# Two half-size score buffers in the attention loop of a four-stage kernel

## The chip, the cores and the metric

The kernel runs on 8 cores of one Trainium2 chip, one sequence of 4096 tokens on each; the cores don't talk to each other. The time is that of the slowest core, in microseconds (us) of the device. A core has a tensor engine (PE, whose weight loads the profile lists as PEld), a vector engine (DVE), a scalar engine (ACT), GpSimd (POOL) and a sync engine (SP) that issues transfers. Each engine takes its instructions in the order in which the program was written for it, and they meet through semaphores.

## The reference

Two layers of an attention part and a feed-forward part, each as x + layernorm(part(layernorm(x))). The change touches the first attention, with 16 heads of 64 columns:

```python
q = hidden_states @ Wq + bq          # k and v likewise; (8, 4096, 1024)
q = q * cos_pos + _rotate_half_interleaved(q) * sin_pos    # k likewise
scores = jnp.einsum('bhqd,bhkd->bhqk', q, k) / jnp.sqrt(HD)
probs = jax.nn.softmax(scores, axis=-1)
ctx = jnp.einsum('bhqk,bhkd->bhqd', probs, v)
```

Behind it come a low-rank GELU network, an attention built on Fourier transforms with a running sum over the sequence, and a gated network of three cycles.

## The kernel before

One program runs the four parts one after another. The first is `build_l0_attn`. It normalises the input and writes it out transposed in bf16 (`xnq`), computes V for all heads into `vw` (each head's 64 columns followed by a column of ones, so 65), and then goes over 8 pairs of heads. For a pair it loads the columns of the weights, computes Q and K of both heads (`qt` and `kt_`: head A on partitions 0 to 63, head B on 64 to 127), rotates them on the vector engine, and then goes over 8 blocks of 512 queries. That makes 64 blocks.

A block is a loop of 16 steps (`kc2`). A step takes 256 keys, two slices of 128 (`sub`). Its parts, with the lines of the kernel before:
- four score products (L1816), for each slice head A and head B, on the upper and lower half of the array (`tile_position`), into `ps_sc`, four accumulator banks of 512 columns;
- one exponential on ACT (L1820) over all 2048 columns into `pt` (bf16), scaled by 0.125;
- four context products (L1839) of `vw` with `pt`, accumulating over the 32 slices of a block: head A in `ps_cxA`, head B in `ps_cxB`. Row 65 gathers the sum of the exponentials.

The first score product of a step waits for the last exponential (`s_ac`) and for the rotation (`s_dv`), the exponential for the step's last score product (`s_mm`), the first context product for the exponential. After 16 steps PE waits until its products are done (`fence`, L126 and L127), the vector engine copies both sums to `cstage` (L1844), PE transposes them (L1854), the vector engine divides (L1862 to L1868) and SP stores 512 x 128 values to `ctxd`.

The order of the work is that of the Python loops: `emit` (L109) appends an instruction to its engine's list, its waits ahead of it (L115). No scheduler moves anything. The V projection (L1668) borrows two of the four banks of `ps_sc` in turn; ACT adds the bias from there (L1672).

Of the other parts the prediction speaks once: the first layer of the feed-forward network (L463), where pairs of products alternate with activations.

Of the kernel before, what the change touches and what calls it, by code (L numbers as in the profile page):

```python
# [8 lines left out]
F32 = mybir.dt.float32  # L9
BF16 = mybir.dt.bfloat16  # L10
AF = mybir.ActivationFunctionType
# [7 lines left out]
TB = 512  # L19
# [1500 lines left out]
def build_l0_attn(p, com, x_ap, y_ap, w, xnq_dram, ctx_dram, pref="t0"):  # L1520
# [5 lines left out]
    s_dv = p.sem(pref + "_dv")  # L1526
    s_ac = p.sem(pref + "_ac")
    s_mm = p.sem(pref + "_mm")
# [4 lines left out]
    def dvc(fn, wait=(), inc=s_dv):  # L1533
        p.emit("vector", fn, wait=list(wait) + [(s_dv, p.cnt(s_dv))], inc=inc)

    tring = TRing(p, pref)
    ps_sc = p.ps(pref + "_sc", [128, 2048], F32)
    ps_cxA = p.ps(pref + "_cxA", [128, 512], F32)
    ps_cxB = p.ps(pref + "_cxB", [128, 512], F32)

# [2 lines left out]
                                                 F32, side="right"))  # L1543
# [21 lines left out]
    HW_ = 65  # L1565

    with p.scope():
# [4 lines left out]
        for g in range(8):  # L1572
            gb = g % 2
            for t in range(TPB):
                gi = g * TPB + t
                wl = []
                if g >= 2:
# [3 lines left out]
                       wait=wl, inc=s_ld[gb], inck=16)  # L1581
            ldv = p.cnt(s_ld[gb])
            for t in range(TPB):
# [4 lines left out]
                       wait=[(s_ld[gb], ldv)], inc=s_dv)  # L1588
                p.emit("scalar", lambda E, x=xt, c=L.stats_q[:, gi:gi + 1]:
                       E.activation(sqdum[:], x, AF.Square, accum_out=c),  # L1590
                       wait=[(s_ld[gb], ldv), (s_ac, p.cnt(s_ac))], inc=s_ac)
# [6 lines left out]
            for t in range(TPB):  # L1598
# [4 lines left out]
                    wait=[(s_dv, finv)])  # L1603
            apply_done = p.fence("vector", s_dv)
            for c in range(8):
# [3 lines left out]
                if c == 0 and g >= 2:  # L1609
# [9 lines left out]
                   wait=[(s_dv, grp_apply[g])], inc=s_xw[gb], inck=16)  # L1619
# [5 lines left out]
    with p.scope():  # L1625
        blk = [p.sb(pref + f"_blk{i}", [128, 8 * TB], BF16) for i in range(2)]
        vw = p.sb(pref + "_vw", [128, 32 * 16 * HW_], BF16)
# [3 lines left out]
                                                    F32, side="right"))  # L1631
# [3 lines left out]
        for k in range(8):  # L1635
            bpar = k % 2
            wait = [(s_wcv, base_cv + k - 1)] if k >= 2 else [(s_wcv, base_cv)]
            p.emit("sync", lambda E, d=stg[:, bpar * D:(bpar + 1) * D],
                   sr=w["wv"][k * 128:(k + 1) * 128, :]: E.dma_start(d, sr),
                   wait=wait, inc=s_wl2[bpar], inck=16)  # L1640
            p.emit("vector", lambda E, d=wvb[:, k * D:(k + 1) * D],
                   sr=stg[:, bpar * D:(bpar + 1) * D]: E.tensor_copy(d, sr),
                   wait=[(s_wl2[bpar], p.cnt(s_wl2[bpar]))], inc=s_wcv)
# [5 lines left out]
        for tb in range(8):  # L1649
            gb = tb % 2  # L1650
            wl = [(s_mm, vt_mm[0])] if tb >= 2 else []
            p.emit("sync", lambda E, gb=gb, tb=tb: E.dma_start(
                blk[gb].ap().rearrange("q (c w) -> q c w", w=TB),
                xnq_dram[:, :, tb * TB:(tb + 1) * TB].rearrange(
                    "c q w -> q c w")),
                   wait=wl, inc=s_xq[gb], inck=16)
            ldq = p.cnt(s_xq[gb])
            for dc_ in range(8):
                psm = ps_sc[:, (dc_ % 2) * 512:(dc_ % 2) * 512 + 512]
                for c in range(8):  # L1660
                    wl = []
                    if c == 0:
                        wl = [(s_xq[gb], ldq), (s_ac, vtc_ac[0])]
                    p.emit("tensor", lambda E, o=psm,
                           l=wvb[:, c * D + dc_ * 128:c * D + (dc_ + 1) * 128],
                           r=blk[gb][:, c * TB:(c + 1) * TB],
                           st=(c == 0), sp=(c == 7):
                           E.matmul(o, l, r, start=st, stop=sp),  # L1668
                           wait=wl, inc=s_mm)
                gv = p.fence("tensor", s_mm)  # L1670
                p.emit("scalar", lambda E, psm=psm, dc_=dc_:
                       E.activation(vtc[:], psm, AF.Identity,  # L1672
                                    bias=bvc[:, dc_:dc_ + 1]),
                       wait=[(s_mm, gv), (s_ac, p.cnt(s_ac))], inc=s_ac)
                vtc_ac[0] = p.fence("scalar", s_ac)
                for t4 in range(4):
                    i, bank, freev = tring.next()
                    p.emit("tensor", lambda E, bank=bank, t4=t4:
                           E.transpose(bank[:, 0:128],
                                       vtc[:, t4 * 128:(t4 + 1) * 128],  # L1680
                                       com.ident_f[:]),
                           wait=[(s_ac, vtc_ac[0]), (s_dv, freev)], inc=s_mm)
                    gv2 = p.fence("tensor", s_mm)
                    kt = tb * 4 + t4
                    p.emit("vector", lambda E, kt=kt, dc_=dc_, bank=bank:
                           E.tensor_copy(  # L1686
                               vw.ap().rearrange("q (t h e) -> q t h e",
                                                 h=16, e=HW_)
                               [:, kt, dc_ * 2:dc_ * 2 + 2, 0:64],
                               bank[:, 0:128].rearrange("q (h e) -> q h e",  # L1690
                                                        e=64)),
                           wait=[(s_mm, gv2), (s_dv, p.cnt(s_dv))], inc=s_dv)
                    tring.free[i] = p.cnt(s_dv)
            vt_mm[0] = p.cnt(s_mm)
# [10 lines left out]
        for j, (key, dst) in enumerate((("rope_c", ropeC), ("rope_s", ropeS))):  # L1705
            wl = [] if j == 0 else [(s_wcv, p.cnt(s_wcv))]
# [4 lines left out]
                   inc=s_wcv)  # L1711
# [6 lines left out]
        qt = p.sb(pref + "_qt", [128, S], BF16)  # L1718
        kt_ = p.sb(pref + "_kt", [128, S], BF16)
        swb = p.sb(pref + "_swb", [128, S], BF16)  # L1720
        pt = p.sb(pref + "_pt", [128, 2048], BF16)
# [5 lines left out]
        last_exp = [0]  # L1727
        last_ctev = [0]
        last_projmm = [vt_mm[0]]
        last_ctx_st = [0]  # L1730
        rope_dv = [0]

        for pair in range(8):
            base_cv = p.cnt(s_wcv)
            for j, (wkey, dst) in enumerate((("wq", wqp), ("wk", wkp))):
                for k in range(8):
                    bpar = k % 2
                    idx = j * 8 + k
                    wait = [(s_wcv, base_cv + idx - 1)] if idx >= 2 else \
# [11 lines left out]
                           wait=[(s_wl2[bpar], p.cnt(s_wl2[bpar])),  # L1751
                                 (s_mm, last_projmm[0]),
                                 (s_dv, p.cnt(s_dv))], inc=s_wcv)
            wpair_done = p.fence("vector", s_wcv)
            qk_ev = {}
            for tb in range(8):
                gb = tb % 2
                wl = [(s_mm, qk_ev.get(("mm", tb - 2), last_projmm[0]))]
# [4 lines left out]
                       wait=wl, inc=s_xq[gb], inck=16)  # L1763
                ldq = p.cnt(s_xq[gb])
                for j, (wsb_, dst, bcl) in enumerate(((wqp, qt, bqc),
                                                      (wkp, kt_, bkc))):
                    pr = tring.banks[j]
                    for c in range(8):
                        wl = []
                        if c == 0:  # L1770
# [4 lines left out]
                               l=wsb_[:, c * 128:(c + 1) * 128],  # L1775
                               r=blk[gb][:, c * TB:(c + 1) * TB],
# [19 lines left out]
                dvc(lambda E, dst=dst: E.tensor_add(dst[:], dst[:], swb[:]))  # L1796
            rope_dv[0] = p.fence("vector", s_dv)

            for qb in range(8):
                for kc2 in range(16):  # L1800
                    for sub in range(2):
                        kc = kc2 * 2 + sub
                        for hh, base in enumerate((0, 64)):
                            wl = []
                            if hh == 0 and sub == 0:
                                wl = [(s_ac, last_exp[0]),
                                      (s_dv, rope_dv[0])]
                            p.emit("tensor", lambda E,
                                   o=ps_sc[:, hh * 1024 + sub * 512:
                                           hh * 1024 + (sub + 1) * 512],  # L1810
                                   l=kt_[base:base + 64,
                                         kc * 128:(kc + 1) * 128],
                                   r=qt[base:base + 64,
                                        qb * TB:(qb + 1) * TB],
                                   tp=(base, 0):
                                   E.matmul(o, l, r, start=True, stop=True,  # L1816
                                            tile_position=tp),
                                   wait=wl, inc=s_mm)
                    gv = p.cnt(s_mm)
                    p.emit("scalar", lambda E: E.activation(  # L1820
                        pt[:], ps_sc[:, 0:2048], AF.Exp, scale=0.125),
                           wait=[(s_mm, gv), (s_ac, p.cnt(s_ac))], inc=s_ac)
                    last_exp[0] = p.cnt(s_ac)
                    for sub in range(2):
                        kc = kc2 * 2 + sub
                        for hh, ps_cx in enumerate((ps_cxA, ps_cxB)):
                            h = pair * 2 + hh
                            wl = []
                            if hh == 0 and sub == 0:
                                wl = [(s_ac, last_exp[0])]  # L1830
                                if kc2 == 0:
                                    wl.append((s_dv, last_ctev[0]))
                            p.emit("tensor", lambda E, o=ps_cx[0:65, 0:TB],
                                   l=vw[:, kc * 1040 + h * HW_:
                                        kc * 1040 + (h + 1) * HW_],
                                   r=pt[:, hh * 1024 + sub * 512:
                                        hh * 1024 + (sub + 1) * 512],
                                   st=(kc == 0), sp=(kc == 31):
                                   E.matmul(o, l, r, start=st, stop=sp),  # L1839
                                   wait=wl, inc=s_mm)  # L1840
                pv_gv = p.fence("tensor", s_mm)
                for hh, ps_cx in enumerate((ps_cxA, ps_cxB)):
                    p.emit("vector", lambda E, hh=hh, ps_cx=ps_cx:
# [46 lines left out]
    for g in range(8):  # L1890
        gb = g % 2
        for t in range(TPB):
            gi = g * TPB + t
            wl = []
# [264 lines left out]
```

How the kernel before makes its waits and increments, by code:

```python
        def f(E, pairs=pairs, fn=fn, hinc=hinc, inck=inck):  # L113
            for h, v in pairs:
                E.wait_ge(h, v)
            ins = fn(E)
            if hinc is not None:
                ins.then_inc(hinc, inck)
# [15 lines left out]
            def f(E, h=h, t=tgt, e=e):  # L134
                if e in ("vector", "scalar", "gpsimd"):
                    E.drain()
                E.nop().then_inc(h, 1)
                E.wait_ge(h, t)
```

## Time and profile before

| | |
|---|---|
| median of 3 runs | 13,221.6 us (13,191.0 to 13,229.4) |
| the profiled execution, its own time | 13,238.4 us |
| its span, on the slowest core (core 6) | 13,236.9 us; the other cores 13,164.3 to 13,197.4 |
| PE, busy share of the span | 45%, 19,160 products |
| PE weight loads | 14% |
| ACT | 24%, 2665 instructions |
| DVE | 24%, 4975 instructions |
| DMA engines, first queue | 8.3% |
| mean granted clock of PE, core 6 | 0.616 |

The granted clock is a share of 2.4 GHz; its two levels are 1.00 (2.4 GHz) and 0.50 (1.2 GHz). Busy shares are means over stages with different limits. Products are pipelined, so their times overlap: the spacing of their starts tells more than the time of one.

### The profile page before, as it was taken

The numbers are of one execution on the slowest core, as the hardware profiler recorded it, in microseconds if no ns is written. First come the engines' busy times: TensorE is split into PE (matmuls) and PEld (weight loads), VectorE is DVE, ScalarE is ACT, GpSimd is POOL, SyncE is SP. The second block draws the span as 40 slices with busy tenths as digits, with TensorE's granted clock in tenths as the row PEclk, the third lists the DMA queues.
The fourth block names the chain that finished last, engine by engine and source line by source line (L and its number), as shares of the span: only waits on it lengthen the run. The fifth ranks groups of instructions, "written<-read, shape, count | busy, mean of one in ns | idle before, by whom it ended". The sixth has DMA issues, their size and how long they took to land.

```text
span 13236.9 us, 72812 instructions; the slowest of 8 cores (13164.3 to 13236.9 us)
## 1 busy us (share of the span) xinstructions
PE 5922.2 (45%) x19160; PEld 1899.2 (14%) x19160; DVE 3124.7 (24%) x4975; ACT 3183.0 (24%) x2665; POOL 28.6 (0%) x10
## 2 busy tenths in 40 slices
PE   2554545455454554545454056543322331444454
PEld 1111111111111111111111021111111110112121
DVE  3111010100101001010100332324454444133334
ACT  1003323233232323323233122201222221022221
POOL 0000000000000000000000000000000000000000
PEclk9665555555555555555555556676666665777776
DMA  2010010100101010010100410020000002100000
GB/s 80 26 45 9 4 30 3 31 4 3 31 4 31 3 32 3 3 31 3 31 4 16 162 37 36 32 70 24 15 13 13 19 13 79 70 13 26 13 26 13
DMA packets 209989, 364.50 MB, mean 28 GB/s; under 512 B 13123, under 2 KB 150469, under 8 KB 209103
## 3 DMA queue, kind: packets, MB, share of 16 engines
q1 hardware_dynamic: 209616, 359.83, 8.3%
q8 instruction: 196, 3.21, 0.1%
q14 instruction: 177, 1.45, 0.0%
HBM read 267.51 MB, written 92.27 MB: 27 GB/s over the span
## 4 chain that ended last, share of the span: by engine, by line
PE 22%; issue 20%; ACT 19%; DVE 15%; DMA 7%; PEld 7%; PEldq 7%; DVEq 1%; SPq 1%; ACTq 1%; POOLq 0%
ACT t_pt L1820 15%; PE t_sc L1816 8%; PE t_cxA L1839 7%; PE t_cxB L1839 6%; PEldq L126 5%; DMA t_blk<-xnq 2%; DMA g_xg<-sc 1%; PEldq L115 1%; DVE g_outT L983 1%; DVE g_twscr L978 1%; DMA t_cg<-ctxd 1%; DVE t_ctout L1868 1%; PEld g_pb L913 1%; PEld g_pa L913 1%; DVE t_cstage L1844 1%
## 5 line engine op out<-in xcount | busy, mean ns | idle before, releaser
L1820 ACT ACTIVATE t_pt<-t_sc 128x2048 bf16<-128x2048 f32 x1024 | 1922.1, 1877 | 4289.7 <-PE t_sc L1816 4289.7
L1839 PE MATMUL t_cxA<-t_pt,t_vw 128*65 128x512 bf16 x2048 | 1224.5, 598 | 2268.9 <-ACT t_pt L1820 2268.9
L1839 PE MATMUL t_cxB<-t_pt,t_vw 128*65 128x512 bf16 x2048 | 1248.5, 610 | 0.0
L1844 DVE COPY t_cstage<-t_cxA 65x512 f32<-65x512 f32 x64 | 44.0, 687 | 5028.2 <-PEq L127 5028.2
L1816 PE MATMUL t_sc<-t_qt,t_kt 64*128 64x512 bf16 x4096 | 1042.3, 608 | 234.9 <-DVEq L127 210.6
L1839 PEld LDWEIGHTS t_cxA<-t_pt,t_vw 128*65 128x65 bf16 x2048 | 309.2, 151 | 3387.6 <-issue 3377.2
L1240 PE MATMUL a_pa<-a_xnT,a_Aq 128*128 128x512 bf16 x256 | 74.1, 441 | 693.6 <-DVEq L127 682.8
L1839 PEld LDWEIGHTS t_cxB<-t_pt,t_vw 128*65 128x65 bf16 x2048 | 333.2, 163 | 238.4 <-issue 228.1
L913 PE MATMUL g_pa<-g_outB,g_w 128*128 128x512 bf16 x768 | 220.7, 439 | 295.9 <-DVEq L127 271.9
L463 PE MATMUL f_ph<-f_ptb,f_v 128*128 128x512 bf16 x512 | 247.9, 584 | 101.1 <-issue 76.2
L1778 PE MATMUL t_ptr<-t_blk,t_wqp 128*128 128x512 bf16 x512 | 138.0, 418 | 320.1 <-DMA t_blk<-xnq 297.1
L1816 PEld LDWEIGHTS t_sc<-t_qt,t_kt 64*128 64x128 bf16 x4096 | 135.4, 106 | 986.9 <-issue 986.9
L1668 PE MATMUL t_sc<-t_blk,t_wvb 128*128 128x512 bf16 x512 | 222.9, 614 | 118.1 <-DMA t_blk<-xnq 92.9
L1416 PE MATMUL a_pa<-a_xnT,a_dinv 128*128 128x512 bf16 x256 | 73.0, 437 | 404.0 <-DVEq L127 393.1
L1854 PE MATMUL t_ptr<-c_ident_f,t_cstage 65*128 65x65 f32 x512 | 115.4, 328 | 276.8 <-DVEq L127 140.5
L942 DVE TENSOR_SCALAR g_trow<-g_trow,g_scr 1x512 f32<-1x512 f32 x24 | 11.4, 474 | 855.0 <-ACTq L127 855.0
L468 ACT ACTIVATE f_htb<-f_ph,f_b1c 128x512 bf16<-128x512 f32 x256 | 176.0, 688 | 153.5 <-PEq L127 151.7
L913 PE MATMUL g_pb<-g_outB,g_w 128*128 128x512 bf16 x768 | 191.7, 395 | 31.4 <-issue 31.4
L206 PE MATMUL f_ptr<-c_ones,f_brow 1*128 1x1 f32 x80 | 17.3, 347 | 384.3 <-POOLq L137 384.3
L1686 DVE CAST t_vw<-t_ptr 128x128 bf16<-128x128 f32 x256 | 75.3, 294 | 480.1 <-PEq L127 480.0
L918 ACT ACT_TABLE_LOAD x24 | 30.8, 1283 | 629.7 <-PEq L127 629.7
L1672 ACT ACTIVATE t_vtc<-t_sc,t_bvc 128x512 f32<-128x512 f32 x64 | 44.0, 687 | 574.2 <-PEq L127 574.2
(343 smaller groups left out, 7113.2 us busy)
## 6 DMA issues: line engine op xcount, KB each, us to landing
t_blk<-xnq SPq DMA_DIRECT2D x72, 1024.0 KB, 5.4
g_xg<-sc SPq DMA_DIRECT2D x96, 512.0 KB, 4.0
t_xga<-x SPq DMA_DIRECT2D x32, 512.0 KB, 9.4
ctxd<-t_ctout SPq DMA_DIRECT2D x64, 256.0 KB, 2.3
t_xgb<-x SPq DMA_DIRECT2D x32, 512.0 KB, 8.5
t_cg<-ctxd SPq DMA_DIRECT2D x32, 512.0 KB, 10.7
sc<-t_xo SPq DMA_DIRECT2D x32, 512.0 KB, 4.3
f_xg<-sc SPq DMA_DIRECT2D x32, 512.0 KB, 6.4
```

The source lines that it names most:

```text
L115: E.wait_ge(h, v)
L126: self.emit(eng, lambda E: E.drain())
L463: E.matmul(o, l, r, start=st, stop=sp),
L468: E.activation(d, s, AF.Gelu_apprx_tanh, bias=bc),
L913: E.matmul(o, l, r, start=st, stop=sp),
L978: sg=sg: E.scalar_tensor_tensor(tw_scr[:], i0, sg, p_cp[:, 0:TB], ALU.mult, ALU.mult),
L1668: E.matmul(o, l, r, start=st, stop=sp),
L1778: E.matmul(o, l, r, start=st, stop=sp),
L1816: E.matmul(o, l, r, start=True, stop=True, tile_position=tp),
L1820: p.emit("scalar", lambda E: E.activation(pt[:], ps_sc[:, 0:2048], AF.Exp, scale=0.125), wait=[(s_mm, gv), (s_ac, p.cnt(s_ac))], inc=s_ac)
L1839: E.matmul(o, l, r, start=st, stop=sp),
L1844: E.tensor_copy(cstage[0:65, hh * 512:hh * 512 + 512], ps_cx[0:65, 0:TB]),
```

## The change

`ps_sc` with 2048 columns becomes two buffers of 1024, `ps_sc2[0]` and `ps_sc2[1]`. The loop over 16 steps becomes one over 32 slices. Slice `kc` uses buffer `kc % 2`: two score products (heads A and B), an exponential of 1024 columns into one half of `pt`, two context products. The first score product of a slice waits for the exponential that last read its buffer (`exp_slot`), that of two slices before. The V projection uses the first 512 columns of each buffer in turn.

```diff
-    ps_sc = p.ps(pref + "_sc", [128, 2048], F32)
+    ps_sc2 = [p.ps(pref + f"_sc{i}", [128, 1024], F32) for i in range(2)]
+    ps_sc = ps_sc2[0]
...
-                psm = ps_sc[:, (dc_ % 2) * 512:(dc_ % 2) * 512 + 512]
+                psm = ps_sc2[dc_ % 2][:, 0:512]
...
+            exp_slot = [0, 0]
             for qb in range(8):
-                for kc2 in range(16):
-                    for sub in range(2):
-                        kc = kc2 * 2 + sub
-                        for hh, base in enumerate((0, 64)):
-                            wl = []
-                            if hh == 0 and sub == 0:
-                                wl = [(s_ac, last_exp[0]),
-                                      (s_dv, rope_dv[0])]
...
+                for kc in range(32):
+                    sl = kc % 2
+                    psl = ps_sc2[sl]
+                    for hh, base in enumerate((0, 64)):
+                        wl = []
+                        if hh == 0:
+                            wl = [(s_ac, exp_slot[sl]), (s_dv, rope_dv[0])]
+                        p.emit("tensor", lambda E,
+                               o=psl[:, hh * 512:(hh + 1) * 512],
...
                     gv = p.cnt(s_mm)
-                    p.emit("scalar", lambda E: E.activation(
-                        pt[:], ps_sc[:, 0:2048], AF.Exp, scale=0.125),
+                    p.emit("scalar", lambda E, sl=sl, psl=psl: E.activation(
+                        pt[:, sl * 1024:(sl + 1) * 1024], psl[:, 0:1024],
+                        AF.Exp, scale=0.125),
                            wait=[(s_mm, gv), (s_ac, p.cnt(s_ac))], inc=s_ac)
-                    last_exp[0] = p.cnt(s_ac)
...
+                    exp_slot[sl] = p.cnt(s_ac)
+                    last_exp[0] = exp_slot[sl]
+                    for hh, ps_cx in enumerate((ps_cxA, ps_cxB)):
+                        h = pair * 2 + hh
+                        wl = []
+                        if hh == 0:
+                            wl = [(s_ac, exp_slot[sl])]
+                            if kc == 0:
+                                wl.append((s_dv, last_ctev[0]))
+                        p.emit("tensor", lambda E, o=ps_cx[0:65, 0:TB],
...
+                               r=pt[:, sl * 1024 + hh * 512:
+                                    sl * 1024 + (hh + 1) * 512],
...
```

The tensor engine at the start of a block, before. `t_sc` are the scores, `t_cxA` and `t_cxB` the context sums; `t0_ac` is the semaphore of ACT's instructions, `t0_dv` that of the vector engine's.

```order
L127 NO_OP
L1816 MATMUL t_sc<-t_qt,t_kt 128x512 [waits t0_ac,t0_dv]
L1816 MATMUL t_sc<-t_qt,t_kt 128x512 x3
L1839 MATMUL t_cxA<-t_pt,t_vw 65x512 [waits t0_ac,t0_dv]
L1839 MATMUL t_cxB<-t_pt,t_vw 65x512
L1839 MATMUL t_cxA<-t_pt,t_vw 65x512
L1839 MATMUL t_cxB<-t_pt,t_vw 65x512
L1816 MATMUL t_sc<-t_qt,t_kt 128x512 [waits t0_ac,t0_dv]
```

The same place now:

```order
L127 NO_OP
L1815 MATMUL t_sc<-t_qt,t_kt 128x512 [waits t0_ac,t0_dv]
L1815 MATMUL t_sc<-t_qt,t_kt 128x512
L1838 MATMUL t_cxA<-t_pt,t_vw 65x512 [waits t0_ac,t0_dv]
L1838 MATMUL t_cxB<-t_pt,t_vw 65x512
L1815 MATMUL t_sc<-t_qt,t_kt 128x512 [waits t0_ac,t0_dv]
L1815 MATMUL t_sc<-t_qt,t_kt 128x512
L1838 MATMUL t_cxA<-t_pt,t_vw 65x512 [waits t0_ac]
L1838 MATMUL t_cxB<-t_pt,t_vw 65x512
```

Groups of four became groups of two, with a wait at the head of each; the context products of a slice stand ahead of the scores of the next slice. ACT at the entry of the loop, before (`t_vtc` belongs to the V projection, `bar` is a barrier of all engines):

```order
L1672 ACTIVATE t_vtc<-t_sc,t_bvc 128x512 [waits t0_mm,t0_ac]
L127 NO_OP
L137 NO_OP
L137 NO_OP [waits bar]
L1820 ACTIVATE t_pt<-t_sc 128x2048 [waits bar,t0_mm,t0_ac]
L1820 ACTIVATE t_pt<-t_sc 128x2048 [waits t0_mm,t0_ac] x1023
```

And now:

```order
L1673 ACTIVATE t_vtc<-t_sc,t_bvc 128x512 [waits t0_mm,t0_ac]
L127 NO_OP
L137 NO_OP
L137 NO_OP [waits bar]
L1819 ACTIVATE t_pt<-t_sc 128x1024 [waits bar,t0_mm,t0_ac]
L1819 ACTIVATE t_pt<-t_sc 128x1024 [waits t0_mm,t0_ac] x2047
```

1024 exponentials of 2048 columns became 2048 of 1024, with the same waits.

## Rows read from the trace of the kernel before

**Rows 1.** The page's chain that ended last: shares of the span by line.
```profile
ACT t_pt L1820 15%; PE t_sc L1816 8%; PE t_cxA L1839 7%; PE t_cxB L1839 6%; PEldq L126 5%; DMA t_blk<-xnq 2%; DMA g_xg<-sc 1%; PEldq L115 1%; DVE g_outT L983 1%; DVE g_twscr L978 1%; DMA t_cg<-ctxd 1%; DVE t_ctout L1868 1%; PEld g_pb L913 1%; PEld g_pa L913 1%; DVE t_cstage L1844 1%
```
**Rows 2.** Busy time by stretch: length, engines with counts, granted clock, DMA.
```profile
core 6: us, PE busy (x) PEld busy (x) DVE busy (x) ACT busy (x) POOL busy (x), PEclk, DMA share, GB/s
1030.00:7250.00 6220.00, 3169.73 (x9592) 835.78 (x9592) 591.31 (x1458) 1923.35 (x1025) 0.00 (x0) 0.55 0.05 14
```
**Rows 3.** Waits from 1030 to 7250 us: total us, times, longest.
```profile
ACT t_pt L1820 <- PE t_sc L1816: 4289.7, 1023, 114.2
...
PE t_cxA L1839 <- ACT t_pt L1820: 2268.9, 1024, 3.5
```
**Rows 4.** Timeline of one step: start, length, instruction, idle before.
```profile
2174.94 0.61 PE L1839 MATMUL t_cxA<-t_pt,t_vw 128*65 128x512 bf16 x1 [2.21 <-ACT t_pt L1820]
...
2175.34 0.63 PE L1839 MATMUL t_cxB<-t_pt,t_vw 128*65 128x512 bf16 x1
...
2176.19 0.63 PE L1839 MATMUL t_cxB<-t_pt,t_vw 128*65 128x512 bf16 x1
...
2176.76 1.03 PE L1816 MATMUL t_sc<-t_qt,t_kt 64*128 64x512 bf16 x4
2177.97 1.88 ACT L1820 ACTIVATE t_pt<-t_sc 128x2048 bf16<-128x2048 f32 x1 [3.18 <-PE t_sc L1816]
...
2180.00 0.61 PE L1839 MATMUL t_cxA<-t_pt,t_vw 128*65 128x512 bf16 x1 [2.21 <-ACT t_pt L1820]
```
**Rows 5.** Timeline of PE around 2176.8 us: the first two score products.
```profile
2176.76 0.61 PE L1816 MATMUL t_sc<-t_qt,t_kt 64*128 64x512 bf16 x2
```
**Rows 6.** Groups of ACT by shape: count, busy us, mean ns of one.
```profile
L1820 ACT ACTIVATE t_pt<-t_sc 128x2048 bf16<-128x2048 f32 x1024 | 1922.1, 1877 | 4289.7 <-PE t_sc L1816 4289.7
...
L1258 ACT ACTIVATE a_n<-a_n 128x2048 f32<-128x2048 f32 x24 | 45.8, 1909 | 22.8 <-DVEq L127 22.7
...
L1323 ACT ACTIVATE a_xnT<-a_xg 128x1024 bf16<-128x1024 f32 x32 | 33.8, 1057 | 302.8 <-DMA a_xg<-sc 299.7 <-ACT a_xnT L1323 0.4
```
**Rows 7.** Timeline of ACT, two short steps in neighbouring blocks.
```profile
2131.29 1.88 ACT L1820 ACTIVATE t_pt<-t_sc 128x2048 bf16<-128x2048 f32 x1 [3.18 <-PE t_sc L1816]
2135.28 1.88 ACT L1820 ACTIVATE t_pt<-t_sc 128x2048 bf16<-128x2048 f32 x1 [2.12 <-PE t_sc L1816]
...
2223.51 1.88 ACT L1820 ACTIVATE t_pt<-t_sc 128x2048 bf16<-128x2048 f32 x1 [3.18 <-PE t_sc L1816]
2227.57 1.88 ACT L1820 ACTIVATE t_pt<-t_sc 128x2048 bf16<-128x2048 f32 x1 [2.18 <-PE t_sc L1816]
```
**Rows 8.** Clock around the first short step (by stretch), and PE's timeline in it.
```profile
2128.30:2131.00 2.70, 2.70 (x8) 0.60 (x8) 0.00 (x0) 0.00 (x0) 0.00 (x0) 0.50 0.00 0
2131.20:2134.20 3.00, 0.89 (x4) 0.36 (x4) 0.00 (x0) 1.88 (x1) 0.00 (x0) 1.00 0.00 0
...
2133.31 0.38 PE L1839 MATMUL t_cxA<-t_pt,t_vw 128*65 128x512 bf16 x1 [2.21 <-ACT t_pt L1820]
2133.53 0.38 PE L1839 MATMUL t_cxB<-t_pt,t_vw 128*65 128x512 bf16 x1
...
2133.95 0.38 PE L1839 MATMUL t_cxB<-t_pt,t_vw 128*65 128x512 bf16 x1
2134.27 0.41 PE L1816 MATMUL t_sc<-t_qt,t_kt 64*128 64x512 bf16 x2
```
**Rows 9.** Feed-forward stage: one stretch, and a row of PE's timeline just before.
```profile
7960.00:7980.00 20.00, 15.18 (x30) 2.01 (x30) 0.00 (x0) 10.28 (x15) 0.00 (x0) 0.50 0.00 0
...
7957.39 1.01 PE L463 MATMUL f_ph<-f_ptb,f_v 128*128 128x512 bf16 x2 [0.33 <-issue]
```

More of the change, by code:

```diff
@@ L1797, in build_l0_attn @@
             rope_dv[0] = p.fence("vector", s_dv)
+            exp_slot = [0, 0]
             for qb in range(8):
-                for kc2 in range(16):
-                    for sub in range(2):
-                        kc = kc2 * 2 + sub
-                        for hh, base in enumerate((0, 64)):
-                            wl = []
-                            if hh == 0 and sub == 0:
-                                wl = [(s_ac, last_exp[0]),
-                                      (s_dv, rope_dv[0])]
[L1808 to L1818, printed above, removed]
@@ new lines, in build_l0_attn @@
+                for kc in range(32):
[7 more added lines that the diff above has]
+                               o=psl[:, hh * 512:(hh + 1) * 512],
+                               l=kt_[base:base + 64,
+                                     kc * 128:(kc + 1) * 128],
+                               r=qt[base:base + 64, qb * TB:(qb + 1) * TB],
+                               tp=(base, 0):
+                               E.matmul(o, l, r, start=True, stop=True,
+                                        tile_position=tp),
+                               wait=wl, inc=s_mm)
@@ L1819, in build_l0_attn @@
                     gv = p.cnt(s_mm)
-                    p.emit("scalar", lambda E: E.activation(
-                        pt[:], ps_sc[:, 0:2048], AF.Exp, scale=0.125),
+                    p.emit("scalar", lambda E, sl=sl, psl=psl: E.activation(
+                        pt[:, sl * 1024:(sl + 1) * 1024], psl[:, 0:1024],
+                        AF.Exp, scale=0.125),
                            wait=[(s_mm, gv), (s_ac, p.cnt(s_ac))], inc=s_ac)
-                    last_exp[0] = p.cnt(s_ac)
[L1824 to L1840, printed above, removed]
@@ new lines, in build_l0_attn @@
+                    exp_slot[sl] = p.cnt(s_ac)
[8 more added lines that the diff above has]
+                        p.emit("tensor", lambda E, o=ps_cx[0:65, 0:TB],
+                               l=vw[:, kc * 1040 + h * HW_:
+                                    kc * 1040 + (h + 1) * HW_],
+                               r=pt[:, sl * 1024 + hh * 512:
+                                    sl * 1024 + (hh + 1) * 512],
+                               st=(kc == 0), sp=(kc == 31):
+                               E.matmul(o, l, r, start=st, stop=sp),
+                               wait=wl, inc=s_mm)
```

## The prediction

> **What bounds the kernel now.** I read the page's chain first, then the busy time by stretch, then the waits of the longest stretch, and last its timeline, instruction by instruction.
>
> The chain names the exponentials (15% of the span), the score products (8%) and the two context products (7% and 6%) [rows 1]. The stretch of the attention loop runs from 1030 to 7250 us: 6220 of 13,237 us, with the tensor engine (PE) busy 3170 us, the scalar engine (ACT) 1923 us, and a mean granted clock of 0.55 [rows 2]. Neither engine is full. The waits say why: ACT sat 4290 us until score products were done, PE 2269 us until an exponential was done, 1024 times [rows 3]. So the loop is a chain of two engines that take turns, and its time is the sum of both, not the larger.
>
> One step of the loop handles two key slices of 128 rows. From the context product at 2174.94 to the same one at 2180.00 it takes 5.06 us [rows 4], and it splits without remainder:
> - context products: starts at 2174.94, 2175.34 (0.40 later) and 2176.19 (two intervals, 0.85), first score product 0.57 after the last: 1.82 us;
> - scores: from 2176.76 to the start of the exponential at 2177.97, 1.21 us. The four products take 1.03 of it; the other 0.18 pass between the end of the products and the start of ACT;
> - the exponential, 1.88 us, ends at 2179.85;
> - 0.15 us until the next context product.
>
> **The change part by part.** The scores get two buffers, and a step becomes two half steps: two score products, an exponential over half the columns, two context products. Products and columns stay as many; the exponentials become 2048 instead of 1024.
>
> The first question is whether two buffers let PE compute the next slice's scores while ACT works on this one. By the order of PE's instructions they do not. The context products of a slice, which wait for that slice's exponential, stand ahead of the next slice's scores, and PE takes its products one after another, as the timeline of the step shows. At the head of the queue stands a wait for the exponential just started; behind it stand two context products, then the wait of the next scores for the exponential two slices back. That one has ended long before it is reached, so the second buffer removes a wait that wasn't there. Nothing new runs side by side; I cost the added score waits at nothing, because the sequencer can take them while the 0.97 us of context products run.
>
> So I price the half step as a chain again, at the clock's lower level (1.2 GHz, granted 0.50), where most steps of before are:
> - Context products. The first interval of 0.40 and the last of 0.57 stay; the two of 0.425 in between go. 0.97 us. The last one is longer than its neighbours, and it now comes twice per 256 keys. Bounds: half of today's, 0.91, and 0.425 + 0.57 = 1.00.
> - Scores. The first two products are done in 0.61 us [rows 5]; two more add only 0.42. Then 0.18 to ACT: 0.79 us. Bounds: half of today's, 0.605, and with the slower second pair (1.03 - 0.40 = 0.63, plus 0.19) 0.82.
> - Exponential. ACT took 1909 ns for 2048 columns and 1057 ns for 1024 in other code of this kernel, so half the columns save 852 ns, and 1877 becomes 1025 ns [rows 6]. Bounds: half of today's, 0.94, and the 1.06 of the row. I take 1.025: the fixed part that the rows leave (1057 - 852 = 205 ns) is near this one's (1877 - 2 x 852 = 173 ns).
> - The pass to PE, 0.15 us, as today; bounds 0.075 (half) and 0.15.
>
> Sum: 0.97 + 0.79 + 1.025 + 0.15 = 2.935 us, twice 5.87, which is 0.81 us more than 5.06. For 1024 steps that is 829 us. The lower bounds add up to half of 5.06, so to nothing lost; the upper ones to 3.03, 1.00 us a step, 1024 us.
>
> The Trainium skill (ScalarE: Activation LUTs, section What ACT_TABLE_LOAD costs) gives an activation with immediate operands as 186 ns and 0.833 ns a column: an estimate of 1.04 us for 1024 columns, by which the sum would be 29 us larger (2048 x 0.014). For 2048 columns it gives 1892 ns where the row has 1877.
>
> The second term is the clock. A step of before is now and then shorter: the exponentials at 2131.29 and 2135.28 are 3.99 us apart, those at 2223.51 and 2227.57 4.06 us [rows 7]. That is one in each of two neighbouring query blocks. PE had worked from 2128.30 to 2131.00 without a pause at a granted 0.50; then the clock read 1.00 from 2131.20 to 2134.20, where its products were quicker [rows 8]. After the change PE never works that long at a stretch: 0.97 + 0.61 = 1.58 us, then a pause of 0.18 + 1.025 + 0.15 = 1.36 us. I expect these short steps to vanish: 64 blocks by some 1.03 us are 66 us. Bounds: none vanish (0), or all do.
>
> The V projection uses the first half of each buffer in turn instead of two neighbouring quarters; each product group still waits for the reading of the one before. Nothing. Projections, rotation, the tail of a block (context out, transposes, divisions) and the three later stages keep their instructions.
>
> Together 829 + 66 = 895 us. Against the profiled execution (13,238.4 us, span 13,236.9) that is 14,133. The median of the three runs is 16.8 us below the profiled one, so the forecast is **14,117 us**, 6.8% more.
>
> **The rivals.**
>
> *The clock rises and stays up (faster).* Short pauses of 1.36 us in place of 2.2 us could keep the clock at its upper level (2.4 GHz). Its place is the whole loop. At that level context products start 0.22 us apart, the first score product comes 0.32 us after the last, and two score products take 0.41 us [rows 8]. A half step would be 0.22 + 0.32 + 0.41 + 0.18 + 1.025 + 0.15 = 2.30 us, a step 4.60, 0.46 less than 5.06: 471 us, from which the 66 that before already gains are lost: 12,816 us. It decides from about 69% of half steps at the upper level on, where 2.935 - 0.635 x 0.69 meets the 2.50 of before. Against it: in the feed-forward stage PE works 1.01 us and pauses 0.33, is busy 15.18 of 20 us, and the granted clock is 0.50 throughout [rows 9]. The new loop is busy 1.58 of 2.94 us, 54%, so sparser than a stretch that stays low. 2 in 100.
>
> *The two buffers overlap after all (much faster).* If the next scores ran beside the exponential, PE would set the pace: 0.97 + 0.61 = 1.58 us a slice, 2048 slices 3236 us in place of 1024 x 5.06 = 5181: 11,276 us. The order of PE's queue speaks against it, and nothing in the trace shows a product passing one that waits. 2 in 100. The Trainium skill (Perfetto Trace Analysis, section Optimizing Tensor Performance) advises that groups rotate through different banks so that the emptying of one overlaps the products of the next; by that rule alone the time would be this one. No run here shows it yet.
>
> *The added waits cost more.* Waits at line 115 on PE's weight queue hold 1% of the chain today [rows 1], at most 132 us, or 0.13 a step. If each doubled, another 132 us come on top: 14,249. 5 in 100.
>
> *The halves are cheaper than the rows say.* If the fixed parts of products, exponential and passes hide in each other, the loss lies between nothing and the clock's 66 us and, say, 13,985. For it speaks only that no row shows this very shape. 4 in 100, of which 1 within the bound of no change.
>
> **How the numbers follow.** The forecast has 87 in 100. With no short step lost it would be 14,051 us, with all upper bounds of the half step 14,312 (13,238.4 + 1024 + 66 - 16.8). I draw 13,985 to 14,290: on the high side it takes in the dear waits, and on the low side, below 14,051, another 0.03 us for each half step (66 us). Less than 0.3% (40 us) a measurement of this kernel can't tell from no change. Faster: the two faster rivals, 0.04. Within: 0.01. Slower: 0.95.
>
> **What would show it.** In the profile after: 2048 exponentials of about 1025 ns; from one to the next about 2.94 us within a block; ACT's idle time before them still ended by the score products, about 1.91 us each time; score products that never start while an exponential runs; the wait of the context products for ACT 2048 times; a granted clock of 0.50 within blocks, with no short steps. ACT busy rises from 1923 to some 2100 us in the loop, and the loop from 6220 to about 7115 us. The forecast is wrong if score products begin during an exponential, if the clock reads 1.00 over whole blocks, or if the spacing of two exponentials is 2.6 us or less.

## The result, and the profile after

The changed kernel takes 14,126.1 us (median of 8 runs, 14,114.6 to 14,143.9); the kernel before took 13,209.1 us beside it (8 runs, 13,187.2 to 13,229.5). The ratio is 1.0694, 95% interval 1.0682 to 1.0706: slower by 917 us. The forecast was 14,117 us, a growth of 895.

| | before | after |
|---|---|---|
| span of the profiled execution | 13,236.9 us | 14,128.6 us |
| exponentials | 1024 of 1.877 us | 2048 of 1.024 us |
| attention loop | 1030 to 7250 us | 1030 to 8140 us |
| mean granted clock in it | 0.55 | 0.52 |
| everything behind it | 5987 us | 5989 us |

The chain that ended last is made of the same four groups of the loop as before [rows 1], in the profile after:

```profile
ACT t_pt L1819 15%; PE t_cxA L1838 9%; PE t_sc L1815 9%; PE t_cxB L1838 6%; PEldq L126 5%; DMA t_blk<-xnq 2%; DMA g_xg<-sc 1%; PEldq L115 1%; DVE g_outT L983 1%; DVE g_twscr L978 1%; DVE t_ctout L1867 1%; PEld g_pb L913 1%; PEld g_pa L913 1%; DVE t_cstage L1843 1%; DVEq L126 1%
```

Busy time by stretch, from the slowest core (core 2): the loop and what follows it. The loop stands against [rows 2].

```profile
core 2: us, PE busy (x) PEld busy (x) DVE busy (x) ACT busy (x) POOL busy (x), PEclk, DMA share, GB/s
...
1030.00:8140.00 7110.00, 3567.33 (x9559) 759.93 (x9580) 588.54 (x1456) 2093.63 (x2045) 0.00 (x0) 0.52 0.04 12
8140.00:14130.00 5990.00, 2315.16 (x8226) 891.54 (x8374) 2273.52 (x3035) 1177.38 (x1505) 0.40 (x3) 0.65 0.11 38
```

Its waits, against [rows 3]: total us, times, longest.

```profile
ACT t_pt L1819 <- PE t_sc L1815: 5016.5, 2045, 111.8
...
PE t_cxA L1838 <- ACT t_pt L1819: 2769.3, 2038, 1.6
```

Both engines waited more for each other: ACT 5017 us instead of 4290, PE 2769 instead of 2269. The timeline of two slices, against the step of [rows 4]:

```profile
2101.95 0.61 PE L1838 MATMUL t_cxA<-t_pt,t_vw 128*65 128x512 bf16 x1 [1.35 <-ACT t_pt L1819]
...
2102.35 0.63 PE L1838 MATMUL t_cxB<-t_pt,t_vw 128*65 128x512 bf16 x1
...
2102.91 0.61 PE L1815 MATMUL t_sc<-t_qt,t_kt 64*128 64x512 bf16 x2
2103.70 1.02 ACT L1819 ACTIVATE t_pt<-t_sc 128x1024 bf16<-128x1024 f32 x1 [1.90 <-PE t_sc L1815]
...
2104.87 0.61 PE L1838 MATMUL t_cxA<-t_pt,t_vw 128*65 128x512 bf16 x1 [1.35 <-ACT t_pt L1819]
...
2105.27 0.63 PE L1838 MATMUL t_cxB<-t_pt,t_vw 128*65 128x512 bf16 x1
...
2105.84 0.60 PE L1815 MATMUL t_sc<-t_qt,t_kt 64*128 64x512 bf16 x2
2106.63 1.02 ACT L1819 ACTIVATE t_pt<-t_sc 128x1024 bf16<-128x1024 f32 x1 [1.90 <-PE t_sc L1815]
```

Read it for what never happens: no score product starts between 2103.70 and 2104.72, while ACT works. PE stands still for 1.35 us and ACT for 1.90, in turn. A slice takes 2.93 us (2103.70 to 2106.63), two take 5.86 in place of 5.06.

The clock within a block, by stretch, where [rows 8] showed it at 1.00 for a while:

```profile
2100.00:2110.00 10.00, 5.31 (x15) 0.97 (x14) 0.00 (x0) 3.52 (x4) 0.00 (x0) 0.50 0.00 0
2110.00:2120.00 10.00, 4.94 (x13) 1.07 (x14) 0.00 (x0) 3.65 (x4) 0.00 (x0) 0.50 0.00 1
```

In the trace of before 89 of the 960 intervals between exponentials of one block are more than 0.1 us shorter than the usual 5.06, by 93 us together. In the trace after not one of 1984 is.

### The profile page after: what moved, and what is told of

It is laid out like the page before. It is cut to its first block, busy times and chain, and to the rows that moved or that the text cites. A ratio compares the mean times of both kernels' runs of the same rounds, so it can differ in the third digit from the quotient of the medians.

```text
span 14128.6 us, 78754 instructions; the slowest of 8 cores (14070.0 to 14128.6 us)
## 1 busy us (share of the span) xinstructions
PE 6312.7 (45%) x18973; PEld 1827.1 (13%) x19160; DVE 3124.6 (22%) x4975; ACT 3358.0 (24%) x3689; POOL 28.6 (0%) x10
## 4 chain that ended last, share of the span: by engine, by line
PE 24%; issue 20%; ACT 19%; DVE 14%; PEld 7%; DMA 7%; PEldq 6%; DVEq 1%; ACTq 1%; SPq 1%; POOLq 0%
ACT t_pt L1819 15%; PE t_cxA L1838 9%; PE t_sc L1815 9%; PE t_cxB L1838 6%; PEldq L126 5%; DMA t_blk<-xnq 2%; DMA g_xg<-sc 1%; PEldq L115 1%; DVE g_outT L983 1%; DVE g_twscr L978 1%; DVE t_ctout L1867 1%; PEld g_pb L913 1%; PEld g_pa L913 1%; DVE t_cstage L1843 1%; DVEq L126 1%
## 5 line engine op out<-in xcount | busy, mean ns | idle before, releaser
L1819 ACT ACTIVATE t_pt<-t_sc 128x1024 bf16<-128x1024 f32 x2048 | 2097.2, 1024 | 5020.3 <-PE t_sc L1815 5020.3
L1815 PE MATMUL t_sc<-t_qt,t_kt 64*128 64x512 bf16 x4096 | 1243.0, 604 | 235.4 <-DVEq L127 210.6
L1838 PE MATMUL t_cxB<-t_pt,t_vw 128*65 128x512 bf16 x2048 | 1298.0, 634 | 0.0
L1838 PEld LDWEIGHTS t_cxA<-t_pt,t_vw 128*65 128x65 bf16 x2048 | 266.9, 130 | 3756.8 <-issue 3756.8
L1815 PEld LDWEIGHTS t_sc<-t_qt,t_kt 64*128 64x128 bf16 x4096 | 217.9, 101 | 1846.6 <-issue 1846.6
```

The lines of the kernel that those rows point to most:

```text
L1815: E.matmul(o, l, r, start=True, stop=True, tile_position=tp),
L1819: p.emit("scalar", lambda E, sl=sl, psl=psl: E.activation(pt[:, sl * 1024:(sl + 1) * 1024], psl[:, 0:1024], AF.Exp, scale=0.125), wait=[(s ...
```

## Experiments

Every time below is a median; ratios are to the kernel before, run on the same chip, where it took 13,208 to 13,221 us.

**One buffer.** The theory: the order of PE's instructions makes the engines take turns, and the second buffer has no work. The rival: it hides something already.

```diff
-                    psl = ps_sc2[sl]
+                    psl = ps_sc2[0]
...
-                            wl = [(s_ac, exp_slot[sl]), (s_dv, rope_dv[0])]
+                            wl = [(s_ac, last_exp[0]), (s_dv, rope_dv[0])]
```

> The changed kernel with a single score buffer: both slices use the first one, and scores wait for the exponential just before instead of the one two slices back. If the second buffer has no work because the order of the tensor engine's instructions makes the engines take turns, the time is that of the changed kernel, 14,126 us within 0.3%, with 2.93 us from one exponential to the next. If the second buffer already hides something, each slice gets longer by what it hides: from 0.1 us a slice on, 14,330 us or more.

Measured: 14,137.4 us, ratio 1.0700 (1.0684 to 1.0716), and 2.93 us from one exponential to the next:

```profile
2101.86 1.02 ACT L1819 ACTIVATE t_pt<-t_sc 128x1024 bf16<-128x1024 f32 x1 [1.90 <-PE t_sc L1815]
2104.79 1.02 ACT L1819 ACTIVATE t_pt<-t_sc 128x1024 bf16<-128x1024 f32 x1 [1.90 <-PE t_sc L1815]
```

The changed kernel's ratio, 1.0694, lies in that interval. The second buffer does nothing in this order.

**Scores ahead.** The same buffers, the other order: `put_scores` holds the score products and the exponential of a slice; the two context products that follow wait for `this_exp`.

```diff
+                put_scores(0)
                 for kc in range(32):
+                    this_exp = exp_slot[kc % 2]
+                    if kc < 31:
+                        put_scores(kc + 1)
...
```

> The changed kernel with one thing moved: the score products of slice n+1 stand ahead of the context products of slice n in the tensor engine's list. If the order alone kept the engines taking turns, scores now run beside the exponential. With the clock at its upper level ACT sets the pace, 1.02 us and some 0.2 us of waiting for its own last instruction, 1.22 us a slice: about 10,600 us; with the clock at 0.50 the tensor engine does, 1.58 us a slice: about 11,280 us. If it was not the order (the banks or the accumulators keep them apart), the time stays near 14,100 us.

Measured: 10,654.2 us, ratio 0.8064 (0.8047 to 0.8082). PE's timeline and ACT's row in a block:

```profile
2074.64 4.44 ACT L1819 ACTIVATE t_pt<-t_sc 128x1024 bf16<-128x1024 f32 x4
2074.70 0.38 PE L1845 MATMUL t_cxA<-t_pt,t_vw 128*65 128x512 bf16 x1 [0.39 <-ACT t_pt L1819]
2074.91 0.38 PE L1845 MATMUL t_cxB<-t_pt,t_vw 128*65 128x512 bf16 x1
2075.22 0.39 PE L1815 MATMUL t_sc<-t_qt,t_kt 64*128 64x512 bf16 x2
2075.81 0.38 PE L1845 MATMUL t_cxA<-t_pt,t_vw 128*65 128x512 bf16 x1 [0.20 <-ACT t_pt L1819]
```

Four exponentials run in one row of 4.44 us, 1.14 us from one start to the next, and the score products at 2075.22 fall inside it: the engines work side by side. The expectation had 1.22 a slice, with ACT setting the pace. Its total came near partly by chance: in the steady part of a block a slice takes 1.13 us, while its first five intervals are 1.12 to 1.91 us, 1.44 on average. What sets the pace is read further down. The clock here, by stretch:

```profile
2070.00:2090.00 20.00, 16.74 (x70) 4.10 (x70) 0.00 (x0) 17.19 (x18) 0.00 (x0) 0.93 0.00 1
2090.00:2100.00 10.00, 8.02 (x36) 2.05 (x36) 0.00 (x0) 9.04 (x10) 0.00 (x0) 1.00 0.00 0
```

So the order alone kept the change from its gain. The prediction's rival of overlapping buffers had 11,276 us, with PE at the clock's lower level; here the clock rises, as the stretches above show. The Trainium skill's advice on rotating banks (Perfetto Trace Analysis, section Optimizing Tensor Performance) holds here, but only with this order; the changed kernel rotates its banks and gains nothing.

**The exponential split, nothing else.** The kernel before, with two exponentials of 1024 columns in a row; both wait for the scores alone, not for the exponential before.

```diff
-                    p.emit("scalar", lambda E: E.activation(
-                        pt[:], ps_sc[:, 0:2048], AF.Exp, scale=0.125),
-                           wait=[(s_mm, gv), (s_ac, p.cnt(s_ac))], inc=s_ac)
+                    for half in range(2):
+                        p.emit("scalar", lambda E, c=half * 1024:
+                               E.activation(pt[:, c:c + 1024],
+                                            ps_sc[:, c:c + 1024],
+                                            AF.Exp, scale=0.125),
+                               wait=[(s_mm, gv)], inc=s_ac)
```

> The kernel before with its exponential of 2048 columns split into two of 1024, one right behind the other; four products at a time as before. It prices the second exponential alone. From the profile of the changed kernel, 2 x 1.024 - 1.877 = 0.17 us a step: 13,385 us, down to 13,290 if two exponentials in a row overlap a little. The rival, that the exponentials' fixed part is nearly all of the 0.81 us a step, gives 14,000 us.

Measured: 13,210.5 us, ratio 0.9998 (0.9988 to 1.0008): no change, a miss of both expectations. The pair, and the second one alone, in ACT's timeline:

```profile
2105.57 1.94 ACT L1822 ACTIVATE t_pt<-t_sc 128x1024 bf16<-128x1024 f32 x2 [3.13 <-PE t_sc L1816]
```
```profile
2106.49 1.02 ACT L1822 ACTIVATE t_pt<-t_sc 128x1024 bf16<-128x1024 f32 x1
```

The second starts 0.92 us after the first, which itself takes 1.02: in a row they overlap by 0.10, and the pair takes 1.94 instead of 1.88. The wait that was left out gives nearly all of that back (3.13 us idle instead of 3.18 [rows 4]): the step takes 5.07 us. So a second exponential costs 0.17 us only where it stands alone, as in the changed kernel. The Trainium skill (ScalarE: Activation LUTs, section What ACT_TABLE_LOAD costs) has about 93 ns for this overlap; the trace agrees with its 0.10 us.

**Pairs in turn, exponential whole.** The kernel before, with `put_pair` for the two score products of a slice.

```diff
+                put_pair(0)
+                put_pair(1)
                 for kc2 in range(16):
...
                     for sub in range(2):
                         kc = kc2 * 2 + sub
...
+                        if kc2 < 15:
+                            put_pair(kc + 2)
```

> The kernel before, with one exponential of 2048 columns, but context and score products in alternating pairs: two context, two score, two context, two score. The tensor engine goes from context to scores twice a step instead of once, as in the changed kernel, with no exponential between. From context to scores 0.14 us more than between two context products; the way back between 0 and 0.2 us: 13,350 to 13,560 us. If going from one kind to the other costs nothing, 13,209 us as before.

Measured: 13,380.3 us, ratio 1.0124 (1.0109 to 1.0139). PE's timeline of one step:

```profile
2105.52 0.61 PE L1842 MATMUL t_cxA<-t_pt,t_vw 128*65 128x512 bf16 x1 [2.29 <-ACT t_pt L1823]
2105.92 0.63 PE L1842 MATMUL t_cxB<-t_pt,t_vw 128*65 128x512 bf16 x1
2106.49 0.61 PE L1815 MATMUL t_sc<-t_qt,t_kt 64*128 64x512 bf16 x2
2107.03 0.64 PE L1842 MATMUL t_cxA<-t_pt,t_vw 128*65 128x512 bf16 x1
2107.46 0.63 PE L1842 MATMUL t_cxB<-t_pt,t_vw 128*65 128x512 bf16 x1
2108.02 0.61 PE L1815 MATMUL t_sc<-t_qt,t_kt 64*128 64x512 bf16 x2
2110.83 0.61 PE L1842 MATMUL t_cxA<-t_pt,t_vw 128*65 128x512 bf16 x1 [2.20 <-ACT t_pt L1823]
```

The step takes 5.31 us, 0.25 more. From context to scores 0.57 us pass where two context products are 0.43 apart; back, 0.54 where two pairs of scores start 0.40 apart. Going over costs 0.14 us each way. The added waits are not what costs it: the trace has them taken (L115) by 2106.06, while the first context products run, and the crossings at 2107.03 and 2108.02 have none left. The last step of a block has no scores behind it, so 15 steps a block pay: 960 x 0.25 would be 240 us, and 161 came (13,380.3 less the 13,219.3 of before beside it). Shorter steps give 65 of the other 79 us back: in this trace 146 of the 960 intervals are short, by 158 us together, where before 89 are, by 93.

**The pause filled.** Six products more for each slice, into the buffer that is not in use: the slice's score products again, whose results nobody reads.

```diff
+                    for _ in range(3):
+                        for hh, base in enumerate((0, 64)):
+                            p.emit("tensor", lambda E,
+                                   o=ps_sc2[1 - sl][:, hh * 512:
+                                                    (hh + 1) * 512],
...
```

> The changed kernel with six more score products after those of each slice, written into the other buffer, whose scores have been used; the next slice's scores overwrite them. They add no result and fit into the pause of PE (six take 1.2 us at the clock's lower level, the pause is 1.35 us), so they cost nothing if nothing else changes: 14,126 us. If the fall of the clock to 0.50 is part of the loss and a busier tensor engine brings it up for good, a slice takes 0.22 + 0.32 + 0.41 + 0.18 + 1.02 + 0.15 = 2.30 us in place of 2.93, and the time is about 12,840 us, faster than before. If the added products get in ACT's way, it is over 14,126 us.

Measured: 12,837.1 us, ratio 0.9719 (0.9704 to 0.9733). A slice in the timeline, and the stretch around it:

```profile
2130.60 1.02 ACT L1819 ACTIVATE t_pt<-t_sc 128x1024 bf16<-128x1024 f32 x1 [1.24 <-PE t_sc L1815]
2131.77 0.38 PE L1850 MATMUL t_cxA<-t_pt,t_vw 128*65 128x512 bf16 x1 [0.70 <-ACT t_pt L1819]
2131.98 0.38 PE L1850 MATMUL t_cxB<-t_pt,t_vw 128*65 128x512 bf16 x1
2132.29 0.39 PE L1815 MATMUL t_sc<-t_qt,t_kt 64*128 64x512 bf16 x2
2132.52 0.81 PE L1835 MATMUL t_sc<-t_qt,t_kt 64*128 64x512 bf16 x6
2132.86 1.02 ACT L1819 ACTIVATE t_pt<-t_sc 128x1024 bf16<-128x1024 f32 x1 [1.24 <-PE t_sc L1815]
```
```profile
2120.00:2170.00 50.00, 34.35 (x220) 9.87 (x220) 0.00 (x0) 22.43 (x23) 0.00 (x0) 1.00 0.00 1
```

The engines still take turns; the clock at 1.00 makes a slice 2.26 us (2130.60 to 2132.86), a hair over it (2.266) on the median. This is the prediction's faster rival, brought about by force: its 2.30 us a slice and 12,816 us were near. In the changed kernel the clock's lower level is worth 1289 us. The run with scores ahead has the upper level too: of the 3472 us between it and the changed kernel, the clock alone gives 1289 here, and running side by side the other 2183.

**One wait less.** The changed kernel, without the exponentials' wait for the exponential before.

```diff
-                           wait=[(s_mm, gv), (s_ac, p.cnt(s_ac))], inc=s_ac)
+                           wait=[(s_mm, gv)], inc=s_ac)
```

> The changed kernel, with the exponentials' wait for the exponential before taken out (its own engine's order and the scores' wait cover it). ACT's second wait takes 0.055 to 0.06 us between the scores' end and the exponential. If every hand-over is on the chain, that comes off 2048 times, 115 to 120 us: about 14,010 us. If the waits run beside something else, 14,126 us.

Measured: 14,016.3 us, ratio 1.0611 (1.0595 to 1.0627): 110 us less than the changed kernel, 0.054 for each of 2048. Exponentials stand 2.87 us apart, with ACT idle for 1.85 instead of 1.90:

```profile
2100.02 1.02 ACT L1819 ACTIVATE t_pt<-t_sc 128x1024 bf16<-128x1024 f32 x1 [1.85 <-PE t_sc L1815]
2102.89 1.02 ACT L1819 ACTIVATE t_pt<-t_sc 128x1024 bf16<-128x1024 f32 x1 [1.85 <-PE t_sc L1815]
```

A wait that was over long before costs its own length when it stands in the hand-over, and the full number of times.

**Further along the same road.** The first scores of the next block ahead of this block's end, the transposes after the fourth slice of the next block (`put_tail`), and the wait of the last run gone:

```diff
+                    if kc < 31:
+                        put_scores(kc + 1, qb)
+                    elif qb < 7:
+                        put_scores(0, qb + 1)
...
+                    if kc == 3 and late is not None:
+                        put_tail(*late)
```

> The kernel with scores ahead of context, carried on: the first scores of the next block stand ahead of the last context products of this one, the transposes and divisions of a block come after the fourth slice of the next, and an exponential waits only for its scores, no longer for the exponential before. If ACT's turns and the block ends are what is left of the loop, the block ends (about 9.4 us, 56 of them) nearly vanish, 450 us, and two exponentials follow each other in 0.92 to 1.0 us as in the run with the split exponential, 200 to 350 us: 9,850 to 10,050 us. If the tensor engine sets the pace there, only the block ends go: 10,200 us.

Measured: 10,450.8 us, ratio 0.7913 (0.7898 to 0.7928): faster again by 203 us, about a third of the least expected (600 to 800). The block ends went as expected: from the last exponential of a block to the first of the next 1.1 us pass where 9.0 did, 443 us for the 56. But the intervals within blocks grew by 262 us (2618 in place of 2355). The place of the transposes in the timeline:

```profile
2090.50 1.02 ACT L1818 ACTIVATE t_pt<-t_sc 128x1024 bf16<-128x1024 f32 x1 [0.81 <-PE t_sc L1814]
...
2093.25 0.31 PE L1830 MATMUL t_ptr<-c_ident_f,t_cstage 65*128 65x65 f32 x2 [1.02 <-DVE t_ctout L1844]
...
2096.03 1.02 ACT L1818 ACTIVATE t_pt<-t_sc 128x1024 bf16<-128x1024 f32 x1 [4.50 <-PE t_sc L1814]
```

The third pair of transposes, and the fourth after it, wait for the vector engine to free their bank, the next scores stand behind, and ACT idles 4.50 us. Half of the block end was moved, not hidden: this interval takes 5.2 us in most blocks instead of 1.13, 231 us together. It is the mistake of the change itself in another place.

Nor do exponentials follow each other in 0.92 to 1.0 us:

```profile
2104.31 1.94 ACT L1818 ACTIVATE t_pt<-t_sc 128x1024 bf16<-128x1024 f32 x2 [0.27 <-PE t_sc L1814]
2106.52 1.94 ACT L1818 ACTIVATE t_pt<-t_sc 128x1024 bf16<-128x1024 f32 x2 [0.27 <-PE t_sc L1814]
```

Every second one does; the other waits for its scores, and a pair takes 2.21 us. That is the slice of the run with the pause filled, 2.266, less one wait of 0.054 (the run with one wait less, above). With scores ahead alone the same two slices take 2.265. So each buffer still goes through the whole chain of a slice, exponential, pass, two context products, two score products, run-out, at the upper clock; two such chains run at once, and their length sets the pace, 1.13 or 1.11 us a slice. Neither engine is full: in a pair ACT idles for 0.27 us, and PE waits too (0.20 us in the timeline of the run with scores ahead). With one pair of transposes behind each of the fourth, seventh, tenth and thirteenth slice:

```diff
-                    if kc == 3 and late is not None:
-                        put_tail(*late)
+                    if kc in (3, 6, 9, 12) and late is not None:
+                        put_tail(*late, parts=[kc // 3 - 1])
```

> The kernel with scores ahead across blocks, whose four transposes of a block no longer stand in one row behind the fourth slice but one each behind the fourth, seventh, tenth and thirteenth. If the row of transposes, each of which waits for the vector engine, is what holds the tensor engine for some 5 us a block there and lets its clock fall, 4 to 7 us a block go, 56 times: 10,060 to 10,230 us. If the divisions of the vector engine cost the same wherever they stand, 10,450 us.

Measured: 10,251.2 us, ratio 0.7752 (0.7730 to 0.7773): 200 us less, just short of the 220 to 390 expected. It is the fastest version, 22% under the kernel before. The steady part of a block still takes 2.21 us for two slices; a third buffer, or another order, was not tried.

## Why the prediction was right

- *The order keeps the engines apart.* Shown by the pair of runs: without the second buffer the time is the same (1.0700 and 1.0694), with the other order it is 0.8064.
- *Context products 0.97 us a slice.* 2101.95 to 2102.91: 0.96. Two slices make 0.11 us more than a step of before.
- *Scores to the exponential 0.79.* 2102.91 to 2103.70: 0.79, twice for 1.21: 0.37 more. This is the largest of the four terms. Two products alone take nearly 0.6 us to run out, where a second pair behind them would have added 0.42.
- *Exponential 1.025.* The page has 1.024, so 0.17 more a step; the run with the split exponential shows that this holds only for exponentials that stand alone. The estimate by the Trainium skill (ScalarE: Activation LUTs, section What ACT_TABLE_LOAD costs), 1.04, was further off.
- *The pass to PE, 0.15.* 2103.70 + 1.02 to 2104.87: 0.15, once more a step.
- *Their sum.* 0.11 + 0.37 + 0.17 + 0.15 = 0.80 against 0.81 forecast; 1024 times 819 us. Block by block the traces give 12.70 us more (31 intervals of 2.927 and a block end of 9.45, where 15 of 5.06 and one of 11.58 stood), 813 us for 64.
- *The clock's term.* That short steps vanish was right, and its size too small: 66 us from one short step a block, read from two blocks, where the trace of before has 89 in 64 blocks, 93 us. The reason given is only in part shown. The prediction points to the 2.70 us in which PE worked without a pause ahead of the short step; but PE works as long in the usual step of before (2174.94 to 2177.79 [rows 4], 2.85 us), and 871 of 960 intervals are not short. What picks the 89 stays open.
- *How near it came.* 813 + 93 = 906, and from the first exponential to the last the two traces differ by 907 (smaller terms cancel). The spans of the two profiled executions differ by 892, the medians by 917, so that 895 fell as near as this is in part luck: the chain was put 16 us too high (829 for 813), the clock's term 27 too low.
- *The waits cost nothing.* The added waits of the score products do not show. In the trace after they are taken (L115) at 2101.96 and 2102.07, while the first context product runs, and the scores start at 2102.91. The run with one wait less tells that this was the place's merit: on ACT's side of the hand-over a wait costs 0.054 us.

Not foreseen: 32 of the 1984 intervals after are 0.28 us longer than the rest, 9 us together. They stand at the same places of the program in the runs with one buffer, with scores ahead and with the pause filled, and the run with one wait less has none, so they go with ACT's list of instructions; why stays open.

## What to carry to other kernels

A second buffer does nothing by itself: on an engine that takes its list in order, the next group's products must also stand ahead of whatever waits for this group. And then two buffers run two chains at once, so the pace is half of one chain (2.265 us for two slices here), unless an engine is full before. Where two engines take turns, smaller pieces make a loop slower, because each hand-over (run-out of products, start of the activation, the pass, every wait instruction) is paid once a piece. Price such a loop by adding up starts from one step of the timeline, and read the granted clock: with pauses of 1.35 us (after) to 2.21 us (before) it stood at 0.50 in most slices.

## What the runs showed of the hardware that I had not expected

- Two exponentials of 1024 columns in a row take 1.94 us, one of 2048 takes 1.88: the fixed part is hidden but for 0.06.
- Useless products in the pauses of PE made the changed kernel 1289 us faster, because the granted clock went from 0.50 to 1.00; it then beat the kernel before by 2.8%.
- The way between score products (half of the array's rows each) and context products costs 0.14 us in either direction at the clock's lower level, with no wait left to take.
